# First layer norm on GpSimd, layer-norm statistics under a tanh, early transposes between recurrent products, last W1 groups by halves

**Profile.** One profiled execution on the slowest core, in us unless ns is written; L12 is line 12 of the kernel. 1 busy time (PEld: TensorE's weight loads), 2 busy tenths in 40 slices (PEclk: granted clock), 3 DMA queues, 4 the chain that ended last, 5 costly groups with the idle time before them and its releaser, 6 DMA issues.

```text
span 423.9 us, 5791 instructions
## 1 busy us (share of the span) xinstructions
PE 408.3 (96%) x2082; PEld 328.7 (78%) x2082; DVE 328.8 (78%) x728; ACT 296.0 (70%) x540; POOL 34.5 (8%) x45
## 2 busy tenths in 40 slices
PE   9999999999999999999999999999999999899982
PEld 8998899987777888999998788778767665344782
DVE  5587767687867877777787788888789797597995
ACT  2466666668767866766677556575989988794686
POOL 2740000000000000000000000000000000580400
PEclk9999999999999999999999999999999999999997
DMA  8330200000900000000000000000000000000046
GB/s 290 147 101 1 73 28 2 2 0 0 369 28 2 1 0 2 0 2 0 1 2 0 2 0 0 0 2 0 2 0 2 1 0 2 0 1 0 2 162 236
DMA packets 5932, 15.46 MB, mean 36 GB/s; under 512 B 784, under 2 KB 1296, under 8 KB 5520
## 3 DMA queue, kind: packets, MB, share of 16 engines
q1 hardware_dynamic: 5616, 14.83, 9.5%
q10 hardware_dynamic: 288, 0.26, 0.2%
HBM read 10.90 MB, written 4.19 MB: 36 GB/s over the span
## 4 chain that ended last, share of the span: by engine, by line
PE 62%; DVE 22%; ACT 13%; issue 2%; DVEq 0%; ACTq 0%
PE bank L414 12%; PE bank L418 12%; PE bank L415 12%; PE bank L424 9%; PE bank L616 7%; PE bank L559 6%; PE bank L540 3%; ACT x L865 2%; DVE cell L1023 2%; ACT gg L727 2%; DVE lnst L1251 2%; DVE hbuf L1036 2%; DVE gi L1021 2%; DVE x_res L1057 2%; ACT x L753 1%
## 5 line engine op out<-in xcount | busy, mean ns | idle before, releaser
L727 ACT ACTIVATE gg<-cell 128x512 f32<-128x512 f32 (+1 forms) x50 | 30.6, 613 | 57.4 <-DVE cell L1023 41.2
L414 PE MATMUL bank<-h_hi,lw_lo 128*128 128x512 f32 (+1 forms) x182 | 70.6, 388 | 0.0
L418 PE MATMUL bank<-h_lo,lw_hi 128*128 128x512 f32 (+1 forms) x182 | 70.6, 388 | 0.0
L415 PE MATMUL bank<-h_hi,lw_hi 128*128 128x512 f32 (+1 forms) x182 | 70.5, 388 | 0.0
L414 PE MATMUL bank<-hs_hi,lw_lo 128*128 128x512 f32 (+1 forms) x128 | 49.6, 387 | 0.2 <-DVE hs_hi L1049 0.2
L670 ACT ACTIVATE gi<-bank,lbias 128x512 f32<-128x512 f32 (+1 forms) x66 | 44.1, 668 | 8.2 <-PE bank L418 6.3
L418 PE MATMUL bank<-hs_lo,lw_hi 128*128 128x512 f32 (+1 forms) x128 | 49.1, 384 | 0.0
L415 PE MATMUL bank<-hs_hi,lw_hi 128*128 128x512 f32 (+1 forms) x128 | 48.8, 382 | 0.0
L670 ACT ACTIVATE go<-bank,lbias 128x512 f32<-128x512 f32 (+1 forms) x66 | 44.6, 675 | 0.0
L670 ACT ACTIVATE gg<-bank,lbias 128x512 f32<-128x512 f32 (+1 forms) x66 | 44.3, 671 | 0.0
L418 PEld LDWEIGHTS bank<-h_lo,lw_hi 128*128 128x128 f32 x182 | 34.2, 188 | 6.8
(11 more groups left out here) (132 smaller groups left out, 795.2 us busy)
## 6 DMA issues: line engine op xcount, KB each, us to landing
x_res<-xs_dram SPq DMA_DIRECT2D x2, 2048.0 KB, 11.0
out_dram<-x SPq DMA_DIRECT2D x16, 256.0 KB, 2.0
xt_in<-xT_dram SPq DMA_DIRECT2D x15, 256.0 KB, 3.7
lw_raw<-lw_dram SPq DMA_DIRECT2D x1, 1536.0 KB, 9.0
mats<-mats_dram SPq DMA_DIRECT2D x1, 384.0 KB, 5.2
lw_raw<-lw_dram SPq DMA_DIRECT2D x1, 256.0 KB, 4.9
xt_in<-xT_dram ACTq DMA_DIRECT2D x1, 192.0 KB, 3.5
mats<-mats_dram SPq DMA_DIRECT2D x1, 192.0 KB, 3.1
```

The costliest lines, as they stand in the source:

```text
L414: nc.tensor.matmul(out, lw_lo[:, wk, cols], hi, start=start, stop=False)
L415: nc.tensor.matmul(out, lw_hi[:, wk, cols], hi, start=False, stop=False)
L418: return nc.tensor.matmul(out, lw_hi[:, wk, cols], lo, start=False, stop=stop)
L727: nc.scalar.activation(gg[:, s, 0:n], cell[:, s, 0:n], ACT.Tanh).then_inc(w.tanh_ready, 1)
```

**Old kernel.**

| | before |
|---|---|
| time, median of 3 | 424.73 us |
| profiled execution, its own time | 425.76 us |
| its span | 423.9 us |
| TensorE busy | 408.3 us (96%) |
| VectorE busy | 328.8 us (78%) |
| ScalarE busy | 296.0 us (70%) |
| GpSimd busy | 34.5 us (8%) |
| chain that ended last, by engine | PE 62%, DVE 22%, ACT 13%, issue 2% |

**Task.**

```python
# adj (128,128), x (64 batches, 128 nodes, 128 channels)
h = relu(einsum('ts,bsh->bth', adj, x @ Wg0 + bg0))
h = relu(einsum('ts,bsh->bth', adj, h @ Wg1 + bg1))
for p in 1..4:                       # windows of p nodes, an LSTM over each, last state written back
    wins = h[:, :nw*p].reshape(B*nw, p, H)
    h[:, arange(nw)*p + p-1] = lstm_last(Wih[p-1], Whh[p-1], bih[p-1], bhh[p-1], wins)
x = layernorm(x + h)                 # first layer norm, over channels
agg = einsum('nm,bmd->bnd', A_hat, x)
t = agg @ W1.T + b1                  # 128 -> 256 channels
t = relu(batchnorm(t, g1, be1))      # over all 64*128 rows
t = t @ W2.T + b2
x = layernorm(x + batchnorm(t, g2, be2))   # second layer norm, the output
```

**Change tried.** Five things are done. GpSimd applies the first round's layer norm to its four groups (16 operations of 128x128), where VectorE had two of the groups and ScalarE the other two. The statistics of early group 5 are taken by VectorE while it waits for the tanh of slot 0's last step. The transposes of early groups 0 and 5 are put after the second of four gates of their step's products with h instead of ahead of these products, and group 5 takes the bank of the tanh gate, not that of the output gate. The third aggregation of round 0 comes ahead of the first products with W1. The products of W1's last two groups are made, read and measured first for one half of the 256 channels and then for the other. In the tail, ScalarE's scalings of groups 7, 14 and 15 and two square roots stand earlier in its order. The diff is shown without most of its unchanged lines.

```diff
+LATE = ((0, FIRST_P4 + 5), (0, FIRST_P4 + 7))
 def gates_of(j):
...
-def early_bank(s, c):
-    return 4 * (1 - s) + 3 - c
+def early_gate(step, c):
+    return 2 if step == (0, FIRST_P4 + 7) else 3 - c
+def early_bank(step, c):
+    return 4 * (1 - step[0]) + early_gate(step, c)
...
         ln_step, ln_var, ln_sd, ln_ready = sem("ln_step"), sem("ln_var"), sem("ln_sd"), sem("ln_ready")
-        x1_dve, x1_act = sem("x1_dve"), sem("x1_act")
+        x1_dve, x1_act, x1_pool = sem("x1_dve"), sem("x1_act"), sem("x1_pool")
         agg_done, agg_ready = sem("agg_done"), sem("agg_ready")
...
         def x1_ready(r, q):
-            if r < EARLY_ROUNDS:
-                return (x1_act, 2 * r + q) if 0 < q < Q - 1 else (x1_dve, 2 * r + 1 + q // (Q - 1))
+            if r == 0:
+                return x1_pool, q + 1
+            if r == 1:
+                return (x1_act, q) if 0 < q < Q - 1 else (x1_dve, 1 + q // (Q - 1))
             late = r - EARLY_ROUNDS
-            return (x1_act, 2 * EARLY_ROUNDS + late * (Q - 1) + q) if q else (x1_dve, 2 * EARLY_ROUNDS + late + 1)
+            return (x1_act, 2 + late * (Q - 1) + q) if q else (x1_dve, 2 + late + 1)
         def unscaled(r, q, k):
...
         def w1_bank(r, q, h):
...
+        def w1_place(g, h):
+            return HC * g + h + 1 if g < G - 2 else HC * (G - 2) + 2 * h + g - (G - 2) + 1
         def sums_ready(eng, half):
...
+            pool.wait_ge(ln_ready, 1)
+            for q in range(Q):
+                for k in range(GB):
+                    c = q * GB + k
+                    last = nc.gpsimd.tensor_scalar(x1[:, c, :], x1[:, c, :], lnsm[:, 0, 4, c:c + 1],
+                                                   lnsm[:, 0, 7, c:c + 1], ALU.mult, ALU.add)
+                last.then_inc(x1_pool, 1)
...
+            def early_groups(s, k):
+                for c, n in enumerate(EARLY.get((s, k), ())):
+                    of, ko = turn_before(s, k)
+                    if n == 0:
+                        sums_ready(pe, 0)
+                    pe.wait_ge(win[of].gate_read,
+                               gates_before(of, ko) + (early_gate((s, k), c) + 1 if n else 0))
+                    to_nat(n, early_bank((s, k), c))
             def window_step(s, k):
...
                     pe.wait_ge(one.gate_read, 3 * G)
-                laid = EARLY.get(turn_before(s, k), ()) if k else ()
+                other = turn_before(s, k) if k else None
+                laid = {early_gate(other, c): n for c, n in enumerate(EARLY.get(other, ()))}
                 hi, lo = (windows(x, p, half, i, j) for x in (h_hi, h_lo))
...
                         pe.wait_ge(w.gate_read, min(gates_before(s, k - 1) + c + 1, gates_before(s, k)))
-                    if 3 - c < len(laid):
-                        pe.wait_ge(raw_out, laid[3 - c] + 1)
+                    if c in laid:
+                        pe.wait_ge(raw_out, laid[c] + 1)
                     last = split_products(wb(bank[4 * s + c], p), ihw(p), gate, hi, lo, True, j == 0)
...
                         last.then_inc(w.gate_done, 1)
-                for c, n in enumerate(EARLY.get((s, k), ())):
-                    of, ko = turn_before(s, k)
-                    if n == 0:
-                        sums_ready(pe, 0)
-                    pe.wait_ge(win[of].gate_read, gates_before(of, ko) if n == 0 else gates_before(of, ko) + 4 - c)
-                    to_nat(n, early_bank(s, c))
+                if (s, k) not in LATE:
+                    early_groups(s, k)
                 if j:
...
                                        None if c else (w.h_ready, k)).then_inc(w.gate_done, 1)
+                        if c == 1 and (s, k) in LATE:
+                            early_groups(s, k)
...
-            def first_product(r, q, alone=False):
+            def last_products(h):
+                for q in (2, 3):
+                    before = 0 if q == 3 else q - 1
+                    pe.wait_ge(w1_read, (ITERS - 1) * (HC * Q) + HC * before + h + 1)
+                    nc.tensor.matmul(w1_bank(ITERS - 1, q, h)[:, :], w1T[:, h, :], aggT[:, q, :],
+                                     start=True, stop=True).then_inc(w1_done, 1)
+            def first_product(r, q):
                 if r == 0:
...
                     pe.wait_ge(agg_ready, r * Q + (Q if q else 2))
-                elif q == 3 and not alone:
+                elif q == 3:
                     pe.wait_ge(agg_ready, r * Q + (Q + 2))
...
                             pe.wait_ge(w1_read, HC + h + 1)
-                    elif q in (0, 2) or alone:
-                        before = 0 if q == 3 else q - 1
-                        pe.wait_ge(w1_read, r * (HC * Q) + HC * before + h + 1)
+                    elif q in (0, 2):
+                        pe.wait_ge(w1_read, r * (HC * Q) + HC * (q - 1) + h + 1)
                     nc.tensor.matmul(w1_bank(r, q, h)[:, :], w1T[:, h, :], aggT[:, q, :],
...
             def first_round():
...
                 aggregate(0, 1)
+                aggregate(0, 2)
                 first_product(0, 0)
                 first_product(0, 1)
-                aggregate(0, 2)
                 aggregate(0, 3)
...
                 norm_round(r)
-            first_product(ITERS - 1, 2, True)
-            first_product(ITERS - 1, 3, True)
+            pe.wait_ge(agg_ready, G)
+            for h in range(HC):
+                last_products(h)
             def add_x1(r, q):
...
-            for q in (2, 3, 0, 1):
-                pe.wait_ge(w1_read, HC * G - (0 if q == 1 else 1 if q == 0 else 2))
+            for q, (last, h) in ((2, (2, 0)), (0, (3, 0)), (3, (2, 1)), (1, (3, 1))):
+                pe.wait_ge(w1_read, w1_place(G - Q + last, h))
                 add_x1(0, q)
             def second_product(q, h):
...
+            def w1_half_out(r, q, h):
+                act.wait_ge(w1_done, w1_place(r * Q + q, h))
+                nc.scalar.activation(h1[:, h, grp(r * Q + q)], w1_bank(r, q, h)[:, :],
+                                     ACT.Identity, bias=vecs[:, V_B1 + h:V_B1 + h + 1]).then_inc(w1_read, 1)
             def w1_out(r, q):
                 for h in range(HC):
-                    act.wait_ge(w1_done, r * (HC * Q) + (HC * q + h + 1))
-                    nc.scalar.activation(h1[:, h, grp(r * Q + q)], w1_bank(r, q, h)[:, :],
-                                         ACT.Identity, bias=vecs[:, V_B1 + h:V_B1 + h + 1]).then_inc(w1_read, 1)
+                    w1_half_out(r, q, h)
             def ln_root(r, var, sd, half=0):
...
                         for c, n in enumerate(EARLY[step]):
-                            raw_group(n, early_bank(step[0], c))
+                            raw_group(n, early_bank(step, c))
                 if (s, k) == (0, FIRST_P4 + 6):
                     ln_root(0, ln_var, ln_sd)
-                elif (s, k) == (1, FIRST_P4 + 6):
-                    normalise(0, 1)
-                elif (s, k) == (0, FIRST_P4 + 7):
-                    normalise(0, 2)
...
                 norm_round(r)
-            for q in (2, 3):
-                w1_out(ITERS - 1, q)
+            for h in range(HC):
+                for q in (2, 3):
+                    w1_half_out(ITERS - 1, q, h)
             def bn_root(u, c):
...
-            for n in (1, 3, 4, 5, 6):
+            for n in (1, 3, 4, 5, 6, 7, 14):
                 second_norm(n)
             last_root(0)
-            second_norm(7)
+            second_norm(15)
             scale_group(0, 0)
...
             last_root(1)
-            second_norm(14)
             scale_group(1, 2)
             scale_group(1, 3)
-            second_norm(15)
             last_root(2)
-            for q in range(Q):
+            for q in range(Q - 1):
                 scale_group(2, q)
             last_root(3)
-            for q in range(Q - 1):
-                scale_group(3, q)
+            scale_group(2, Q - 1)
+            scale_group(3, 0)
+            scale_group(3, 1)
             last_root(4)
+            scale_group(3, 2)
             scale_group(4, 0)
...
                     ln_variance(ln, 1, ln_var, 2)
-                    normalise(0, 3)
+                elif (s, k) == (0, NSTEP - 1):
+                    raw_stats(5)
                 elif left:
...
                     ln_factors(ln, 0, ln_sd, ln_ready, 1)
-                elif (s, k) == (1, FIRST_P4 + 6):
-                    raw_stats(5)
-                elif (s, k) == (0, FIRST_P4 + 7):
-                    normalise(0, 0)
             def w1_stats(g, h):
-                dve.wait_ge(w1_read, HC * g + h + 1)
+                dve.wait_ge(w1_read, w1_place(g, h))
                 V.bn_stats(st1[:, h, g, :], h1[:, h, grp(g)]).then_inc(st1_done, 1)
...
                 ln_variance(ln, r % 2, ln_var, r + 1)
-                dve.wait_ge(x1_act, 2 * (r - 1))
+                dve.wait_ge(*((x1_pool, Q) if r == 2 else (x1_act, 2)))
                 ln_factors(ln, r % 2, ln_sd, ln_ready, r + 1)
...
             layer_norm(3, (3, 4))
```

(8 more changed lines are left out.)

**Forecast.** TensorE was taken to bound the windows, with ScalarE and VectorE close behind. Gains of 2.5 + 1.2 + 0.8 = 4.5 us, with some 0.3 us perhaps lost to new waits, gave 420.5 us, between 419.0 and 422.8.

**Outcome.** Run time went down by 0.65%.

The changed kernel takes 422.01 us, the median of five runs (421.74 to 423.09), against 424.73 us before (five runs, 424.49 to 425.45). The ratio is 0.9935, 95% interval 0.9919 to 0.9951: 2.7 us faster, where 4.2 us were forecast, and inside the stated range of 419.0 to 422.8 us.

The account below looks back on a forecast made before the run.

Parts of the forecast that it names:

- Windows and first round: LSTM windows up to the first products with W1: TensorE's gaps close and ScalarE is freed, 2.5 us gained.
- 1.8 us to the two moved transposes: Early groups 0 and 5: their products with h find operands ready, closing 1.6 us of gaps and about 0.2 us restart.
- 0.2 us of restart: TensorE at the two moved groups: about 0.2 us of restart goes along with the 1.6 us of closed gaps.
- the freed ScalarE and the earlier third aggregation together: Before W1: two 1.64 us normalisations leave ScalarE, aggregate's copy comes over 2 us earlier, third aggregation fills the rest: 0.7 us.
- GpSimd off the path: First layer norm: 16 operations at 0.29 us take about 5 us, done near 305 us; TensorE asks from about 310.
- Batch norm, forecast 1.2 us: Before W2: first channel half's statistics and aggregate no longer follow the last product; ending chain loses about 1.2 us.
- ScalarE paces the W2 stage: W2 stage behind the batch norm: paced by ScalarE, it keeps the 1.2 us gained ahead of it.
- Tail, forecast 0.8 us: Tail: ScalarE is the path, waiting 0.56 and 0.50 us for factors; earlier roots hide most of both, 0.8 us.
- The 0.3 us kept back for new waits in rounds 1 to 3: Rounds 1 to 3, engines closely matched: some 0.3 us may be lost to new waits.
- a way to a slower kernel, 425.8 us: GpSimd's operations cost several times 0.29 us or slow VectorE's; first aggregation waits some 5 us for x1; slower: chance 0.04.

**Why the forecast was right in direction and too high in size.**

The main cause of the measured 2.7 us is that TensorE no longer stands in the last turns of the LSTM windows and ahead of the first product with W1. I set the traces to an event that the change doesn't move, a product on VectorE at 296.4 us. From there up to the batch norm 2.65 us were gained (2.78 us to the first product with W2, less 0.13 us that belong to the W1 halves), of the 3.2 us by which ScalarE's last operation came earlier in the profiled executions. It takes two parts: with the two moved transposes put back alone the kernel took 423.43 us, and the first product with W2 came 1.45 us later; with the first layer norm back on ScalarE and VectorE alone it took 423.76 us, and that product came 2.22 us later.

**Windows and first round, forecast 2.5 us: 2.65 us, right in size, but built up in another way.** The forecast gave 1.8 us to the two moved transposes (1.6 us of waits, 1.0 us for a sum and 0.6 us for an output gate, and 0.2 us of restart), and 0.7 us to the freed ScalarE and the earlier third aggregation together. Both waits did close. But the terms were added up as if each stood alone, and they don't. TensorE and ScalarE pace the last turns together: with the norm back on ScalarE, TensorE gives its lead back in a single wait of 1.47 us for the output gate of the next turn, and the first aggregation starts as late as in the kernel before (15.65 us behind the event, 15.64 us before). Taking ScalarE's normalisations away is what lets the moved transposes count: without that 2.22 us were lost, where the forecast had 0.7 us for it and the third aggregation together. That the sum came out near 2.65 us is in part luck. The 0.2 us of restart have no row of their own, and no run shows them: putting the two transposes back cost 1.45 us, not 1.8 us.

Even in the changed kernel a wait of 0.2 us for an output gate appears, ahead of the transposes of groups 6 and 7, which the forecast didn't have: a closed wait lets TensorE run into the next buffer's reader. With the two transposes put back it is gone. The third aggregation doesn't stand alone either. The first aggregation starts 1.58 us earlier and the next round's transposes 2.70 us, so the copy and the third aggregation together gained 1.1 us; with the third aggregation behind the first products again only 0.4 us of it was lost.

**GpSimd off the path: right, at the wrong price, and not for nothing.** The 16 operations were to take 0.29 us each, by a cast of the same size, and to be done near 305 us. They took 13.3 us, to 313.35 us. The third group's data were ready at 309.8 us, and TensorE came to them at 312.4 us (310.58 us and two aggregations of 0.89 us): 2.6 us of slack, the least of the four groups. TensorE never waited for them, but with much less to spare than the forecast had, and that part is luck. Two costs that the forecast left out do come with GpSimd's part, since they go with the norm put back: about 0.26 us of time outside the span (2.06 us against 1.80 us in the mean), and 0.17 us ahead of the tail. There VectorE stands 0.20 us amid the last batch norm's factors in all six traced kernels with the norm on GpSimd. Here is the step in the changed kernel, then the same step with the norm put back, as in the kernel before (timelines; idle time is in brackets):

```profile
391.83 0.16 DVE L946 SCALAR_TENSOR_TENSOR bnsm<-bnsm 128x1 f32<-128x1 f32 x1 [0.20 <-DVE bnsm L944]
```

```profile
392.89 0.16 DVE L941 SCALAR_TENSOR_TENSOR bnsm<-bnsm 128x1 f32<-128x1 f32 x1
```

Why code on GpSimd does this is open.

**Batch norm, forecast 1.2 us: 0.13 us. This is the term that failed.** The forecast had the first channel half's statistics out of the way early and so the chain behind the last output shortened. It left out two orders. On VectorE, four pieces still lie behind the last output: one group's statistics (0.6 us), the first half's factors (0.8 us), the last group's statistics (0.7 us), the aggregate with its variance (0.8 us), from 357.99 us to the variance at 360.83 us. VectorE in the changed kernel (timeline):

```profile
357.99 0.67 DVE L1194 BATCH_NORM_STATS2 st<-h 128x6 f32<-128x512 f32 x1
...
359.20 0.22 DVE L1243 SCALAR_TENSOR_TENSOR bnsm<-bnsm,vecs 128x1 f32<-128x1 f32 x1
359.34 0.69 DVE L1194 BATCH_NORM_STATS2 st<-h 128x6 f32<-128x512 f32 x1
360.06 0.59 DVE L1248 BATCH_NORM_AGGREGATE mv<-st 128x2 f32<-128x96 f32 x1
360.68 0.15 DVE L1229 TENSOR_SCALAR bnsm<-mv 128x1 f32<-128x1 f32 x1
```

And on ScalarE the square root of the second half stands ahead of the first scaled group of the first half, whose factors are ready at 359.42 us; it is taken at 360.87 us. With the groups put back in their old order alone the kernel took 422.33 us, and from the first aggregation to the first product with W2 it was 0.13 us longer. With the halves kept and only that root moved behind the second scaled group, it took 420.85 us, and the first product with W2 came 1.23 us sooner. So over a microsecond was held up behind that root: an early result is worth nothing while its reader's queue holds it behind a later one. It is not all the halves' gain. In the kernel before, too, the first half's factors were ready at 362.8 us and the second half's root, ahead of the first scaled group, came at 363.51 us, so moving the root alone would have given some 0.8 us there, by an estimate from these rows; the rest, about half a microsecond, needs the halves as well. No run tried the root alone.

The forecast also said that ScalarE paces the W2 stage. In the traces before and after, the chain that ended last runs through TensorE alone there, 27.75 us for its 64 matmuls. That did no harm: the stage keeps its length either way.

**Tail, forecast 0.8 us: 0.6 us.** ScalarE's two waits of 0.56 and 0.50 us shrank by 0.56 us in all. The rest stays because VectorE's statistics and factors end last now. With the old order alone back, the tail was 0.58 us longer.

**The 0.3 us kept back for new waits in rounds 1 to 3** weren't needed: of 2.70 us gained at the next round's transposes, 2.65 us are left at the end of the products with W1.

Together: 2.65 us, 0.13 us and 0.6 us, less the 0.17 us ahead of the tail, are the 3.2 us of the traces. Less the 0.26 us outside the span, 2.9 us are left; the medians say 2.7 us, and the remaining 0.2 us are within the scatter of the executions (421.74 to 423.09 us in the changed kernel).

The forecast named a way to a slower kernel, 425.8 us, if GpSimd's small operations cost several times 0.29 us, or slow VectorE, and the first aggregation waits for them. It had the price right (843 ns for one in the mean, three times 0.29 us, and VectorE was slowed) and the effect wrong, since over 10 us lie between the factors at 300.0 us and the first aggregation at 310.58 us.

**What to carry to other kernels.**

When two engines pace a stretch together, the gaps of one are not a sum to be collected: take a gap away in thought, then look which buffer's reader the engine meets next. A result that is made earlier must also be read earlier: follow each in-order queue behind it to the next instruction that waits for something later, here a square root for the other half. Before work goes to GpSimd, price it by the same operation and not by one of the same size (442 ns alone here, against 291 ns for the cast), look at what VectorE does at that time, and leave slack for twice the lone cost in the mean and four times in one operation. And compare traces from an event that the change doesn't move, then look at what the time has outside the span: here a part that was off the path still cost 0.4 us of what it won.

**What the runs showed of the hardware.**

GpSimd's tensor_scalar on 128x128 took from 442 to 1915 ns, depending on what VectorE did. These are GpSimd's operations in the changed kernel, from two short stretches of its timeline, and then VectorE's:

```profile
303.60 0.44 POOL L406 TENSOR_SCALAR x<-x,lnsm 128x128 f32<-128x128 f32 x1
...
305.59 1.92 POOL L406 TENSOR_SCALAR x<-x,lnsm 128x128 f32<-128x128 f32 x1
```

```profile
304.06 0.71 DVE L1075 TENSOR_TENSOR hbuf<-go,gg 128x512 f32<-128x512 f32 x1 [0.77 <-ACT gg L766]
...
305.33 0.82 DVE L1090 TENSOR_TENSOR hs_lo<-hbuf,hs_hi 128x512 fp32r<-128x512 f32 x1
306.07 0.68 DVE L1058 TENSOR_TENSOR cell<-gf,cell 128x512 f32<-128x512 f32 x1
306.67 0.68 DVE L1060 TENSOR_TENSOR gi<-gi,gg 128x512 f32<-128x512 f32 x1
307.38 0.69 DVE L1062 TENSOR_TENSOR cell<-cell,gi 128x512 f32<-128x512 f32 x1
```

The 0.44 us fell where VectorE was idle (the 0.77 us before 304.06), the 1.92 us where it ran operations on two SBUF tensors back to back. Such an operation took 0.69 us alone and 0.82 us in several places beside GpSimd, so both lose, GpSimd far more. The cost to the path was small: ScalarE's tanh at 303.33 us starts 6.81 us after the event that the executions are set to, 6.55 us in the kernel before, so it comes 0.26 us later. It is GpSimd's doing: with the two transposes put back it is 6.81 us as well, with the norm back on ScalarE and VectorE 6.55 us.

The Trainium skill, "SBUF — State Buffer", section "Who interferes with whom", says that a VectorE instruction with two SBUF inputs contends with a GpSimd instruction that reads SBUF. The trace agrees in kind: 442 ns against 1915 ns. The Trainium skill, in the same section of "SBUF — State Buffer", says that the order of issue decides who blocks. The trace doesn't show this so plainly: the GpSimd operation of 305.59 us starts ahead of VectorE's at 306.07 and 306.67 us, and yet these ran at their lone 0.68 us while it took 1.92 us. No run here took VectorE's load away to measure the lone cost of all 16.
